# Gelu read straight from PSUM with its clip in the product, eight experts in two token halves, a weight bound from a Gram matrix, and an added mask on the last tile

## What was changed

1. The gelu reads the gate's product straight from PSUM (with the bias and the scale), and the minimum with 7 is taken behind it: DVE's product now takes the minimum of the gelu's output with its value at 7, and multiplies by up. POOL's clip also subtracts. One ACT pass per expert is gone.
2. Eight experts instead of four are computed in parts, and the parts are two halves (tiles 3 and 2, then tiles 1 and 0). The down product and the sum of these experts go by halves too. In a half, gate and up share one PSUM bank. The rings of gelu and up tiles have eight places instead of four, some of them in memory that the query selections held before.
3. The bound of the weights is the root of the largest entry of a Gram matrix, summed on TensorE by 32 products of the upper 16 bits of each weight. Before, ACT summed magnitudes in four passes. A power on POOL gives the root.
4. In the scores of the last tile (tile 0) the causal mask is added by one more product into the bank, and POOL's select behind the Exp is left out there. The elements of this mask are set early.
5. The tables of cosine and sine come in two loads, the later tokens' half first. Two of the four exponents of the routing are a power on POOL instead of an Exp on ACT.
6. The four lists of jobs are in a new order: among others the pair jobs (pr) lie ahead of most jobs M, most idle products between them are gone, and the weight scale comes behind M.3.3 instead of M.1.7; in ACT's list the first three gelus stand ahead of the two Exp for the routing that it keeps (before, all four stood ahead of the first gelu).

The core of the diff:

```diff
+GLU_TOP = float(np.float32(LIMIT / (1.0 + np.exp(-ALPHA * LIMIT))))
...
-SPLIT = 4
-PART_TILES = ((0, 1), (2,), (3,))
-PARTS = [(e, part) for part in range(len(PART_TILES)) for e in range(SPLIT)]
+SPLIT = 8
+PART_TILES = ((0, 1), (2, 3))
+TURNS = [(e, part) for part in range(len(PART_TILES)) for e in range(SPLIT)] + [(e, None) for e in range(SPLIT, E)]
...
+def gate_bank(n, e, part):
+    return (e - SPLIT) % 2 if part is None else n % 4
...
+def up_bank(n, e, part):
+    return 2 + (e - SPLIT) % 2 if part is None else n % 4
...
+def down_place(n, e, part):
+    return DOWN_EARLY[n % 2] if part == 0 else DOWN_ALL[n % 4]
...
+DOWN_EARLY, DOWN_ALL = (0, 2), (0, 2, 1, 3)
+PRODUCT_FREE = bank_turns(lambda n, e, part: {gate_bank(n, e, part), up_bank(n, e, part)})
...
-        RING = 4
-        glu, low, acts = (sb(n, [P, RING, S]) for n in ("glu", "low", "acts"))
-        acc, y_out = sb("acc", [P, NT, D]), sb("y_out", [P, NT, D])
+        RING, OWN = 8, 4
+        glu_s, low_s = (sb(n, [P, OWN, S]) for n in ("glu", "low"))
+        glu, low = ([t[:, k, :] if k < OWN else early[:, S * (2 * (k - OWN) + which):S * (2 * (k - OWN) + which + 1)] for k in range(RING)]
+                    for which, t in enumerate((glu_s, low_s)))
+        acts_all = sb("acts", [P, 4 * S])
...
+            def late_keys():
+                pool.first(g.memset(mask_t[:].bitcast(F32), 0.0)).then_inc(pads, 1)
+                pool.wait_ge(pads, 3)
+                pool.first(g.affine_select(out=mask_t[:], in_=mask_t[:], compare_op=ALU.is_ge, fill=NEG, base=0,
+                                pattern=[[0, NG], [1, P]], channel_multiplier=-1)).then_inc(late_rdy, 1)
...
+            def weights_root():
+                pool.wait_ge(x_read[0], filled("spread"))
+                pool.first(g.tensor_tensor(w_root[:], w_square[:], half[:], ALU.pow)).then_inc(root_done, 1)
...
-            def clip(e):
-                pool.wait_ge(low_done, turns(e))
-                pool.first(g.tensor_scalar(low[:, e % RING], low[:, e % RING], 2 * LIMIT, None, ALU.min)).then_inc(clip_done, 1)
...
+            def exponents(t):
+                pool.wait_ge(diff_done, t + 1)
+                pool.first(g.tensor_tensor(lexp[:, t, :], euler[:].to_broadcast([P, E]), ldiff[:, t, :], ALU.pow)).then_inc(pool_lexp, 1)
...
+            def clip(e, part=None):
+                pool.wait_ge(low_done, turn(e, part))
+                at = low[e % RING][:, TOKENS[part]]
+                pool.first(g.tensor_scalar(at, at, 2 * LIMIT, LIMIT + 1.0, ALU.min, ALU.subtract)).then_inc(clip_done, 1)
...
+                masked = GROUPS[n][0] == NT - 1 and j == i
+                if masked:
+                    pe.wait_ge(late_rdy, 1)
+                    pe.first(mm(ps_s[:, s % SCORE_BANKS, :], ident_bf[:], mask_t[:], start=True, stop=False))
+                pe.first(mm(ps_s[:, s % SCORE_BANKS, :], Ks[:, half, kk, cols(j)], Qs[:, kk, :, cols(i)], start=not masked, stop=True)).then_inc(sc_mm, 1)
...
+                if j == i and t < NT - 1:
                     pe.wait_ge(causal, 4 * (t + 1))
                 else:
...
+            def gram(c):
+                pe.wait_ge(gu_in, 16)
+                if free(f"gr.{GRAM - 1}"):
+                    pe.wait_ge(x_read[0], free(f"gr.{GRAM - 1}"))
                 else:
                     pe.wait_ge(done["qs.A"], 1)
+                upper = gu_s[:].rearrange("p e w f -> p (e w f)").bitcast(BF16).rearrange("p (n two) -> p n two", two=2)[:, :, 1]
+                blocks = 2 * E // GRAM
+                for k in range(blocks * c, blocks * (c + 1)):
+                    last = pe.first(mm(x_bank[0][:, 0:P], upper[:, cols(k)], upper[:, cols(k)], start=(k == 0), stop=(k == 2 * E - 1)))
+                if c == GRAM - 1:
+                    last.then_inc(x_fill[0], 1)
...
+            def await_bank(e, part):
+                free = PRODUCT_FREE[turn(e, part) - 1]
+                if free:
+                    pe.wait_ge(glu_done, free)
+                    pe.wait_ge(low_done, free)
...
             def gate(e, part=None):
-                if e % 2 == 0:
-                    pe.wait_ge(low_w, e // 2 + 1)
+                pe.wait_ge(low_w, e // 2 + 1)
                 await_inputs(e, part)
-                if last_of_bank(e, part):
-                    pe.wait_ge(relu_done, last_of_bank(e, part))
-                first_products(e, 0, ps_s[:, e % 2, :], TOKENS[part]).then_inc(gate_mm, 1)
+                await_bank(e, part)
+                products(e, part, 0, gate_place(e, part)).then_inc(gate_mm, 1)
...
+            def down_product(e, part=None):
+                n = turn(e, part)
+                bank = down_place(n - 1, e, part)
+                pe.wait_ge(act_done, n)
...
-                if e >= RING:
-                    pe.wait_ge(acc_done, e - RING + 1)
-                for i in range(NT):
-                    last = pe.first(mm(down_bank[e % 4][:, cols(i)], acts[:, e % RING, cols(i)], dn_s[:, e, :], start=True, stop=True))
+                if DOWN_FREE[n - 1]:
+                    pe.wait_ge(acc_done, DOWN_FREE[n - 1])
+                for k in range(NT if part is None else 2):
+                    last = pe.first(mm(down_bank[bank][:, cols(k)], act_half(n)[:, cols(k)], dn_s[:, e, :], start=True, stop=True))
                 last.then_inc(down_mm, 1)
...
-            def sum_weights(c):
-                act.wait_ge(gu_in, 16)
-                q = slice(4 * c, 4 * c + 4)
-                act.alone()
-                a.activation(gu_hi[:, q].rearrange("p e w f -> p (e w f)"), gu_s[:, q].rearrange("p e w f -> p (e w f)"), ACT.Abs,
-                             accum_out=w_sum[:, c:c + 1]).then_inc(sum_done, 1)
...
-                act.wait_ge(gate_mm, turns(e, part))
-                act.wait_ge(biases, 2)
+                act.wait_ge(gate_mm, turn(e, part))
+                if part is not None:
+                    act.wait_ge(up_mm, turn(e, part))
+                act.wait_ge(moe_in, 64)
+                act.wait_ge(scale_done, 3)
                 if e >= RING:
-                    act.wait_ge(act_done, e - RING + 1)
-                at = TOKENS[part]
-                act.first(a.activation(glu[:, e % RING, at], ps_s[:, e % 2, at], ACT.Relu, bias=gate_b[:, e:e + 1], scale=w_neg[:])).then_inc(relu_done, 1)
+                    act.wait_ge(act_done, turn(e - RING, None if e - RING >= SPLIT else 1))
+                act.first(a.activation(glu[e % RING][:, TOKENS[part]], gate_place(e, part), ACT.Gelu_apprx_sigmoid, bias=gub_s[:, e, 0:1],
+                             scale=w_pos[:])).then_inc(glu_done, 1)
...
             def up(e, part=None):
...
-                act.wait_ge(up_mm, turns(e, part))
-                act.wait_ge(biases, 2)
+                act.wait_ge(up_mm, turn(e, part))
+                if part is not None:
+                    act.wait_ge(gate_mm, turn(e, part))
+                act.wait_ge(biases, 1)
                 if e >= RING:
-                    act.wait_ge(act_done, e - RING + 1)
-                at = TOKENS[part]
-                act.first(a.activation(low[:, e % RING, at], ps_s[:, 2 + e % 2, at], ACT.Relu, bias=up_b[:, e:e + 1], scale=w_neg[:])).then_inc(low_done, 1)
-            def gated(e):
-                act.wait_ge(relu_done, turns(e))
-                act.wait_ge(const_rdy, 5)
-                act.first(a.activation(glu[:, e % RING], glu[:, e % RING], ACT.Gelu_apprx_sigmoid, bias=limit[:], scale=-1.0)).then_inc(glu_done, 1)
+                    act.wait_ge(act_done, turn(e - RING, None if e - RING >= SPLIT else 1))
+                act.first(a.activation(low[e % RING][:, TOKENS[part]], up_place(e, part), ACT.Relu, bias=up_b[:, e:e + 1], scale=w_neg[:])).then_inc(low_done, 1)
...
-            def weights_sum():
-                dve.wait_ge(sum_done, 4)
-                dve.first(v.tensor_reduce(w_all[:], w_sum[:], AX_X, ALU.add)).then_inc(all_done, 1)
+            def weights_largest():
+                dve.wait_ge(x_fill[0], filled(f"gr.{GRAM - 1}"))
+                dve.alone()
+                dve.first(v.tensor_reduce(w_all[:], x_bank[0][:, 0:P], AX_X, ALU.max)).then_inc(x_read[0], 1)
...
-            def weights_scale():
+            def weights_square():
                 dve.wait_ge(x_fill[0], filled("spread"))
                 dve.alone()
-                dve.first(v.tensor_scalar(w_inv[:], x_bank[0][:, 0:1], TINY, 1.0 / W_TOP, ALU.max, ALU.mult)).then_inc(x_read[0], 1)
-                dve.wait_ge(x_read[0], filled("spread"))
+                dve.first(v.tensor_scalar(w_square[:], x_bank[0][:, 0:1], TINY, None, ALU.max)).then_inc(x_read[0], 1)
+            def weights_scale():
+                dve.wait_ge(root_done, 1)
+                dve.first(v.tensor_scalar(w_inv[:], w_root[:], 1.0 / W_TOP, None, ALU.mult)).then_inc(inv_done, 1)
+                dve.wait_ge(inv_done, 1)
                 dve.first(v.tensor_scalar(w_neg[:], w_inv[:], -1.0 / X_TOP, None, ALU.mult)).then_inc(scale_done, 1)
```

(134 more changed lines are left out.)

133 lines of the change are left out of this document (69 added, 64 removed).

## The computation

```python
x = x + attention(layernorm(x))                     # rope, causal softmax, 16 / 4 heads of 8
h = layernorm(x)
logits = h @ router_w + router_b
topv, topi = top_k(logits, 4);  scores = softmax(topv) spread over the 16 experts
gu = einsum('th,ehf->tef', h, gate_up) + gate_up_bias
gate, up = min(gu[..., ::2], 7), clip(gu[..., 1::2], -7, 7)
act = (up + 1) * gate * sigmoid(1.702 * gate)
x = x + einsum('te,teh->th', scores, einsum('tei,eih->teh', act, down) + down_bias)
```

## Where the time went without the edit

| | before |
|---|---|
| time, median of 3 runs | 113.02 us |
| the profiled execution's own time | 112.75 us |
| its span on the slowest core | 111.1 us (cores 109.8 to 111.1) |
| PE busy | 100.7 us, 91% |
| DVE busy | 89.2 us, 80% |
| ACT busy | 83.7 us, 75% |
| POOL busy | 58.6 us, 53% |
| PE's share of the chain that ended last | 54% |
| DVE's and ACT's share of it | 26% and 8% |

### One profiled run, no edit

One profiled execution on the slowest core, in us unless ns is written; L12 is line 12 of the kernel. 1 busy time (PEld: TensorE's weight loads), 2 busy tenths in 40 slices (PEclk: granted clock), 3 DMA queues, 4 the chain that ended last, 5 costly groups with the idle time before them and its releaser, 6 DMA issues.

```text
span 111.1 us, 2236 instructions; the slowest of 8 cores (109.8 to 111.1 us)
## 1 busy us (share of the span) xinstructions
PE 100.7 (91%) x750; PEld 63.0 (57%) x750; DVE 89.2 (80%) x262; ACT 83.7 (75%) x173; POOL 58.6 (53%) x70
## 2 busy tenths in 40 slices
PE   4957979999999999999899998889999999999840
PEld 1335747775546364535436576655886676685630
DVE  0667589999899779915977888687899998899980
ACT  4012365897799898999966599999998999998600
POOL 6960000000044529999995721099996696884600
PEclk9999589999999999999999999999999999999998
DMA  1999998500000000000000000000000000000003
GB/s 48 145 288 339 319 326 246 219 0 3 0 0 6 0 0 0 6 0 3 0 0 0 0 6 0 3 0 0 6 0 0 0 3 0 0 0 9 0 0 94
DMA packets 2604, 5.74 MB, mean 52 GB/s; under 512 B 656, under 2 KB 2080, under 8 KB 2336
## 3 DMA queue, kind: packets, MB, share of 16 engines
q1 hardware_dynamic: 2592, 5.60, 17.1%
HBM read 5.33 MB, written 0.26 MB: 50 GB/s over the span
## 4 chain that ended last, share of the span: by engine, by line
PE 54%; DVE 26%; ACT 8%; issue 6%; DMA 2%; POOL 1%; DVEq 0%; POOLq 0%; ACTq 0%
PE ps_s L617 11%; DVE negmax L922 9%; PE ps_s L545 7%; PE ps_o L559 7%; DVE acc L1014 5%; PE ps_m L670 4%; DVE acts L1002 3%; PE ps_m L519 3%; PE ps_x L670 3%; ACT glu L780 3%; PE ps_o L625 3%; ACT low L789 2%; DMA X<-x 2%; PE ps_m L517 2%; PE ps_o L670 2%
## 5 line engine op out<-in xcount | busy, mean ns | idle before, releaser
L417 POOL TENSOR_SCALAR low<-low 128x512 f32<-128x512 f32 x16 | 24.6, 1540 | 10.2 <-ACT low L789 9.4
L402 POOL TENSOR_SCALAR_AFFINE_SELECT probs<-probs 128x512 f32<-128x512 f32 x16 | 9.9, 636 | 28.4 <-ACT probs L745 28.4
L617 PE MATMUL ps_s<-x2hl,gu_hi 128*128 128x512 f16 (+2 forms) x96 | 21.0, 309 | 0.7 <-ACT low L789 0.2
L745 ACT ACTIVATE probs<-ps_s 128x512 f32<-128x512 f32 x40 | 21.0, 614 | 0.8 <-PE ps_s L545 0.5
L922 DVE TENSOR_REDUCE negmax<-ps_m 128x1 f32<-128x512 f32 (+3 forms) x30 | 18.0, 633 | 1.3 <-PE ps_m L519 1.3
L789 ACT ACTIVATE low<-ps_s,up_b,w_neg 128x512 f32<-128x512 f32 (+2 forms) x24 | 15.5, 652 | 0.7 <-PE ps_s L617 0.4
L780 ACT ACTIVATE glu<-ps_s,gate_b,w_neg 128x512 f32<-128x512 f32 (+2 forms) x24 | 15.2, 649 | 0.5 <-PE ps_s L617 0.5
L617 PE MATMUL ps_s<-x2hl,gu_lo 128*128 128x512 f16 (+2 forms) x48 | 14.5, 308 | 0.0
L1002 DVE SCALAR_TENSOR_TENSOR acts<-low,glu 128x512 f32<-128x512 f32 x16 | 12.8, 808 | 1.2 <-ACT glu L794 1.2
L392 POOL TENSOR_SCALAR gu_hi<-gu_s,w_scale 128x512 f16<-128x512 f32 x8 | 13.4, 1677 | 0.2
L545 PE MATMUL ps_s<-Qs,Ks 128*128 128x512 bf16 x40 | 13.5, 381 | 0.0
(11 more groups left out here) (170 smaller groups left out, 187.2 us busy)
## 6 DMA issues: line engine op xcount, KB each, us to landing
gu_s<-gate_up SPq DMA_DIRECT2D x1, 2048.0 KB, 14.4
dn_s<-down SPq DMA_DIRECT2D x1, 1024.0 KB, 14.9
selq_s<-sel_q SPq DMA_DIRECT2D x1, 768.0 KB, 8.3
con<-consts SPq DMA_DIRECT2D x1, 640.5 KB, 6.6
X<-x SPq DMA_DIRECT2D x2, 128.0 KB, 2.6
out<-y_out SPq DMA_DIRECT2D x4, 64.0 KB, 1.6
selk_s<-sel_k SPq DMA_DIRECT2D x1, 192.0 KB, 6.7
w_s<-w_qkv SPq DMA_DIRECT2D x1, 176.0 KB, 3.8
```

The source lines that it names most:

```text
L417: pool.first(g.tensor_scalar(low[:, e % RING], low[:, e % RING], 2 * LIMIT, None, ALU.min)).then_inc(clip_done, 1)
L617: last = pe.first(mm(bank[:, at], w[:, e, which, :], x2hl[:, xp, at], start=(k == 0), stop=(k == 2)))
L745: act.first(a.activation(probs[:, slot(t, j), kk, half, :], ps_s[:, s % SCORE_BANKS, :], ACT.Exp)).then_inc(exp_done, 1)
```

## A guess before measuring

It took PE, DVE and ACT as nearly full from 78 us, with PE needing its 35 us still: 113.0 - 2.8 - 1.7 - 0.7 + 1.0 = 108.8 us, range 106.3 to 112.0; faster by over 1%: 0.86.

## On the chip

The kernel now needs 7.3% more time.

The kernel took 120.99 us (median of 4 runs, 120.85 to 121.32) where the kernel before takes 113.03 us: a ratio of 1.0726, 95% interval 1.0681 to 1.0770. It is slower by 8 us; 4.2 us less were predicted.

A forecast was written before the change was run, and what follows sets the result against it.

The forecast's parts named there:

- DVE, already at 11.78 of 12, sets the pace: Experts: DVE paces, late weight scale and Gram's 3.5 us delay products, end 113.5 us; within 1% 0.08, slower 0.06.
- 2.8 us for both together: Experts, above all 63 to 78 us: dropping ACT's activation pass and starting eight experts early saves 2.8 us.
- the 9 us between PE's 35 us of expert products and the 44 us of the stretch: 63.1 to 107.3 us: the rest beside PE's 35 us for sixteen experts, where the gain must come from.
- scores should start 2 to 3 us earlier, of which I count 1.7: Stretch filling the pair banks: without ACT's four magnitude sums, 4.2 us, scores start earlier; 1.7 us saved.
- the 0.7 us for the select: Last tile's scores: the causal select, 636 ns, leaves the way to its value product; 0.7 us saved.
- 1.0 in all: Cost of 32 Gram products on PE, at most 0.11 us each, and ACT's extra Exp-gelu turns: 1.0 us.

## Review

### Why the prediction was wrong

**The main cause is a cost that the prediction put at nothing: work moved to GpSimd (POOL).** The change turns the experts' clip on POOL from a minimum into a minimum and a subtraction, cuts half of the clips in two, and gives POOL two exponents as powers. The clips took 37.1 us where they had taken 24.6 us, the powers 3.05 us each, and POOL ran without a gap from 72 to 113 us with DVE's products waiting 9.0 us for it. With the subtraction left out the ratio to the kernel before fell from 1.073 to 1.016, with the powers made additions to 1.044, with both to 1.006: 7.5 of the 8.2 us that 1.073 makes of 113 us. In the other direction, the kernel before with nothing but a second operation in its clip was 3.4 us slower. The prediction named PE, DVE and ACT as the full engines and looked at POOL only for the select that went. Yet the clip was the costliest group of the profile, 1540 ns for each of sixteen experts, and between the first clip and the last POOL had only 6.1 us of gaps, 0.38 us for each expert, because it also had a piece of the weights to do there. The second operation alone added 0.51 us to each; the kernel after added the halves and two powers to that. What the prediction named as the strongest way to no gain ("DVE, already at 11.78 of 12, sets the pace") was the wrong engine: DVE was busy for 8.74 of 12 us in 78 to 90 us, and POOL for 11.40.

**The step "2.8 us for both together" (the freed ACT pass and eight experts in halves) failed on its own too.** The freed pass was real: the gelu took 776 ns straight from PSUM, and ACT's busy time fell by 10.1 us. But the prediction took the 9 us between PE's 35 us of expert products and the 44 us of the stretch for room. Some 6 us of them were other work of PE: transposes, projections, routing. PE was free for about 3 us: 0.93 us without work and eleven idle products (their results are not used) of some 1.2 us in 62 to 76 us, and two waits of 0.51 us before the last down products. From 76 to 104 us it was busy 27.99 of 28 us. In the kernel after, with the subtraction left out of the clip and additions for the powers, PE is busy 28.00 of 28 us there again, so that lighter work of ACT gives nothing. And the 3 us weren't taken: the time without work in 62 to 76 us is 1.43 us, the eleven idle products are still there, and the last down product waits 1.67 us. The expert products begin at 62.8 us (before: 63.0) and the last down product at 106.4 us (106.2). Why the halves didn't close the gaps in 62 to 76 us was not isolated. (ACT's 9.75 of 10 us and DVE's 7.42, which the prediction gave for 63 to 78 us, are those of 68 to 78 us.)

**The step "scores should start 2 to 3 us earlier, of which I count 1.7" failed, and the 0.7 us for the select (a select takes 0.64) didn't show either.** The scores began at 28.9 us instead of 29.7 us, and the first expert product came at 63.1 us instead of 63.0 us. Here also it was mostly not ACT that was waited for: in the kernel before, the chain of waits from 17 to 26 us is DVE's row maxima (3.08 and 5.39 us), and from 26 to 44 us it is PE, busy 14.00 of 14 us from 30 us on. The Gram that took the place of ACT's sums lies on PE. Leaving out 28 of its 32 products (with POOL's two costs also left out) brought 1.2 us by the medians and 1.6 us by the ratios, the first expert product came 1.2 us earlier, and the ratio was 0.992. What the select gave by itself was not tried.

**The step "1.0 in all" for the Gram products and ACT's turns between its tables was too small.** A product was bounded at 0.11 us; in the chain 16 of them took 0.92 us, 0.057 us each, so 1.84 us for 32. The price of one was too high, but it was set off against idle products, and with 28 left out, 1.61 us by that price, 1.2 to 1.6 us went from the time. The table turns cost little: with ACT's two Exp of the routing made copies, POOL's two costs left out in both kernels, the ratio went from 1.0061 to 1.0025, 0.4 us, and by the medians 0.2 us. The Trainium skill, in "ScalarE activation tables: per-element evaluation and per-set limits", section "What a function is on this engine", has two functions of different sets one load of 1283 ns apart; the trace agrees, with 1283 ns for a load. That doesn't make it a cost of the kernel: PE's products ahead of the routes filled the same time.

What remains open: with POOL's two costs and most of the Gram removed, and nothing else, the kernel is 0.8% faster than before, not 3.7%. How the rest divides between the new order, the halves and the mask wasn't isolated.

### What to carry to other kernels

Before work is moved or an operation is added to an instruction on an engine "that has time", add up its gaps in the stretch in which its results are wanted, all its other work counted: POOL had 6.1 us of them for sixteen clips, 0.38 us each. The time per turn alone misleads: with 2.05 us for a clip and 2.18 us of PE for an expert there seemed to be room, and the kernel was 3.4 us slower. Freeing an engine brings something only where the pacing engine waits for it; take the idle time of the pacing engine in windows, not the gap between the span and the work that you counted. And a bound moved from an engine with slack (ACT's sums) to a full one (PE's Gram) costs most of its length, however cheap each piece is: 1.2 to 1.6 us for 28 products of 0.057 us.

### What the runs showed of the hardware

- The second operation of a two-operation instruction isn't free on GpSimd. Durations of the clip in the kernel before (first) and in that kernel with a second operation (second), shortest, median and longest, in ns:

```profile
L417 POOL TENSOR_SCALAR low<-low x16: 1483/1485/1833, 72.1 to 103.2; 128x512 f32<-128x512 f32 x16
```

```profile
L417 POOL TENSOR_SCALAR low<-low x16: 1917/1918/2424, 70.8 to 104.9; 128x512 f32<-128x512 f32 x16
```

  0.43 us more for 512 elements a partition, 0.85 ns each. For 256 elements the shortest were 845 ns with one operation and 1071 ns with two. The Trainium skill's "GPSIMD Engine Reference", section "Elementwise — side-by-side cycle accounting", has a body of up to two operations bound by its ports at 1.03 cycles per element, by which the second would cost nothing; here the measurement differs, and it decides.
- A power on GpSimd is dear and grows with its elements: 128x16 took 3.05 us, where an addition of the same form took 0.21 us and a power on 128x1 in the same kernel some 0.6 us.
- The same clip comes in longer forms (up to 1833 ns with one operation, 2424 ns with two), and most of the 512 clips of the kernel after were long ones. What lengthens them wasn't isolated.
